# First quarters of a routed feed-forward layer reordered, and the sums of W1 blocks moved from GpSimd to VectorE

## What was changed

The kernel's first quarters are put in another order on ScalarE, VectorE and TensorE: for quarter 0, the copies of the first block product come ahead of the splits of later blocks, the block products P5 and P6 take their three passes together, ScalarE's split of the next W1 comes ahead of the last x block. The making of tables and the W2 splits of quarter 0 move behind, or into, quarter 1. GpSimd makes the W1 sums of quarters 0 to 2 alone, the first of them only after the last token selection; from the fourth quarter on VectorE makes them, at the end of the step two quarters ahead. All sums now lie in one buffer, so the second load of W2 is issued during the first stage.

```diff
-    SPLIT_W1 = [NT - 9, NT - 8, NT - 6, NT - 5]
+    SPLIT_W1 = {NT - 9: 0, NT - 8: 3}
+    FIRST_ORDER = (0, 3, 1, 2)
...
 (SyncE)
             load_w1(0, 1, 1)
+            sp.wait_ge(s_xlo, DK + 2 * (NCH - 3))
+            sp.wait_ge(s_lt, NCH - 2)
+            load_w2(1, 1)
...
-            sp.wait_ge(s_w1lo, len(GROUPS) + 3)
-            load_w2(1, 1)
...
 (GpSimd)
-            for c in range(NCH - 3):
+            for c in range(NCH - 2):
                 store_chunk(c)
-            pool.wait_ge(s_acc, NT - 12)
-            sum_w1(0)
-            ...
-            sum_w1(1)
-            store_chunk(NCH - 3)
...
             pool.wait_ge(s_zero, 1)
+            pool.wait_ge(s_sel, BATCH)
+            sum_w1(0)
...
             pool.wait_ge(s_tp, DK)
+            sum_w1(1)
             gather_quarters(1, 0)
+            sum_w1(2)
             gather_quarters(1, 1)
...
                 for q in range(QN):
-                    g = QN * e + q
-                    if 1 <= g < E * QN - 1:
-                        sum_w1(g + 1)
...
 (ScalarE: the order of quarter 0 written out)
+            for pair in range(2):
+                act.wait_ge(s_prod, 1 + pair)
+                (copy of the first product, pair)
+            first_hi(T1, ...); first_hi(B22, ...); first_hi(T2, ...)
+            (hold pair 0); first_hi(T3, ...); (hold pair 1)
+            split_w1(0, 0, 0)
+            first_hi(T4, ...)
+            relu 0; split_w1(0, 0, 1); relu 1, 2, 3; split_w1(0, 0, 2); split_w1(0, 0, 3)
+            copies(0, 1)
             for half in range(2):
                 split_w2(0, 0, half)
+            relus_and_w1(0, 1, True)
+            for half in range(2):
+                split_w2(0, 1, half)
             with act.Fori(0, E - 1) as i:
-                for u in range(1, QN + 1):
+                for u in range(2, QN + 2):
                     step(i, u)
...
 (VectorE)
                 end_fourth(u, 0)
-                if not last:
+                if u == 1:
+                    split_w2(0, 0, 0)
+                elif not last:
                     split_w1(i, u, 0)
                 dve.wait_ge(s_prod, event(i, u, P7B))
                 end_fourth(u, 1)
+                if u == 1:
+                    split_w2(0, 0, 1)
+                    split_w1(i, u, 0)
+
+            def sum_w1(i, u):
+                slot = u % 2
+                dve.wait_ge(s_stage[slot], steps(i, 0, 8) + 16 * (A_LOADS[slot] + u // 2 + 2))
+                dve.wait_ge(s_w1lo, steps(i, u + 1, len(GROUPS)) + 3)
+                (the four sums, nc.vector.tensor_tensor in place of nc.gpsimd.tensor_tensor)
...
                 for half in range(2):
                     split_w2(i, u, half)
+                if sums:
+                    sum_w1(i, u)
...
+            adds(0, 1)
+            rest_of_step(0, 1)
             make_tables()
             dve.wait_ge(s_idx, 1)
-            for half in range(2):
-                split_w2(0, 0, half)
 
             with dve.Fori(0, E - 1) as i:
-                for u in range(1, QN + 1):
+                for u in range(2, QN + 2):
...
 (TensorE, quarter 0)
-                pe.wait_ge(s_x0hi, 4)
-                multiply(P5, lower(0)[0][:, RIGHT], 0, WITH_HIGH)
-                multiply(P5, lower(0)[1][:, RIGHT], 1, WITH_HIGH)
                 pe.wait_ge(s_x0lo, 3)
-                multiply(P5, lower(0)[0][:, RIGHT], 0, WITH_LOW).then_inc(s_prod, 1)
-                multiply(P5, lower(0)[1][:, RIGHT], 1, WITH_LOW).then_inc(s_prod, 1)
+                multiply(P5, lower(0)[0][:, RIGHT], 0).then_inc(s_prod, 1)
+                multiply(P5, lower(0)[1][:, RIGHT], 1).then_inc(s_prod, 1)
```

More of the change, by code:

```diff
@@ L288, in moe_kernel, with w1_sum, w1_group @@
         x_sums = h_quart.rearrange("p (b k n) -> p b k n", b=4, k=2)
-        second_w1_sums = stage[:, 3, :, :].rearrange("p k (h n) -> p k h n", h=2)
-        def w1_sum(n, second=False):
-            return second_w1_sums[:, n, :, :] if second else w1_sums[:, n, :, :]
+        def w1_sum(n):
+            return w1_sums[:, n, :, :]
         def w1_raw(fh, kh, slot):
             return stage[:, slot, 2 * kh:2 * kh + 2, fh * TW:(fh + 1) * TW]
-        def w1_group(grp, slot, second=False):
+        def w1_group(grp, slot):
             if grp == 0:
@@ L303, in w1_group @@
                 return w1_raw(1, 1, slot)
-            both = slice(2 * (grp - 1), 2 * grp)
-            return (second_w1_sums if second else w1_sums)[:, both, :, :].rearrange("p b k n -> p (b k) n")
+            return w1_sums[:, 2 * (grp - 1):2 * grp, :, :].rearrange("p b k n -> p (b k) n")
         def x_raw(kh, th):
@@ L487, in sum_w1 @@
             def sum_w1(g):
-                slot, second = g % 2, g == 1
+                slot = g % 2
                 pool.wait_ge(s_stage[slot], 16 * (A_LOADS[slot] + g // 2 + 1))
-                if g >= 2:
-                    pool.wait_ge(s_w1lo, len(GROUPS) * (g - 1) + 3)
-                nc.gpsimd.tensor_tensor(w1_sum(0, second), w1_raw(1, 0, slot), w1_raw(1, 1, slot), ALU.add
+                if g >= 1:
+                    pool.wait_ge(s_w1lo, len(GROUPS) * (g - 1) + (4 if g == 1 else 3))
+                nc.gpsimd.tensor_tensor(w1_sum(0), w1_raw(1, 0, slot), w1_raw(1, 1, slot), ALU.add
                                         ).then_inc(s_comb, 1)
                 pool.wait_ge(s_comb, 4 * g + 1)
-                nc.gpsimd.tensor_tensor(w1_sum(1, second), w1_sum(0, second), w1_raw(0, 0, slot), ALU.subtract
+                nc.gpsimd.tensor_tensor(w1_sum(1), w1_sum(0), w1_raw(0, 0, slot), ALU.subtract
                                         ).then_inc(s_comb, 1)
-                nc.gpsimd.tensor_tensor(w1_sum(2, second), w1_raw(0, 0, slot), w1_raw(1, 0, slot), ALU.subtract
+                nc.gpsimd.tensor_tensor(w1_sum(2), w1_raw(0, 0, slot), w1_raw(1, 0, slot), ALU.subtract
                                         ).then_inc(s_comb, 1)
                 pool.wait_ge(s_comb, 4 * g + 2)
-                nc.gpsimd.tensor_tensor(w1_sum(3, second), w1_raw(0, 1, slot), w1_sum(1, second), ALU.subtract
+                nc.gpsimd.tensor_tensor(w1_sum(3), w1_raw(0, 1, slot), w1_sum(1), ALU.subtract
                                         ).then_inc(s_comb, 1)
@@ L513, in sum_x @@
                                         ).then_inc(s_tcomb, 1)
-            for c in range(NCH - 3):
+            for c in range(NCH - 2):
                 store_chunk(c)
-            pool.wait_ge(s_acc, NT - 12)
-            sum_w1(0)
-            pool.wait_ge(s_lt, NCH - 2)
-            pool.wait_ge(s_xlo, DK + 2 * (NCH - 3))
-            sum_w1(1)
-            store_chunk(NCH - 3)
             def gather_early():
@@ L653, in split_w1 @@
                 if grp in (1, 2):
-                    act.wait_ge(s_comb, steps(i, u + 1, 4) + 2 * grp)
-                nc.scalar.activation(split_part(w1s, grp, HI), w1_group(grp, slot, u == 0), ACTF.Copy
+                    act.wait_ge(s_comb, steps(i, u + 1, 4) + 2 + grp)
+                nc.scalar.activation(split_part(w1s, grp, HI), w1_group(grp, slot), ACTF.Copy
                                      ).then_inc(s_w1hi, 1)
@@ L689, in _ @@
                 if n in SPLIT_W1:
-                    if n == SPLIT_W1[2]:
+                    if SPLIT_W1[n] == 3:
                         act.wait_ge(s_lt, NCH)
                         act.wait_ge(s_xlo, DK + 2 * (NCH - 1))
-                    split_w1(0, -1, SPLIT_W1.index(n))
+                    split_w1(0, -1, SPLIT_W1[n])
+            split_w1(0, -1, 1)
+            split_w1(0, -1, 2)
             def late_first(i):
@@ L711, in first_hi @@
                 nc.scalar.activation(xes[block[0]][:, HI, block[1], :, :], source, ACTF.Copy).then_inc(s_x0hi, 1)
[L713 to L722, removed]
             def copy_first(i, u, pair):
@@ L758, in relus_and_w1, with copies @@
                     split_w1(i, u, 3)
-            def step(i, u, last=False):
+            act.wait_ge(s_tp, 2)
+            first_hi(B11, y_ps[:, 0:2, LEFT])
+            nc.scalar.activation(x_raw(0, 1), y_ps[:, 0:2, RIGHT], ACTF.Copy).then_inc(s_x0c, 1)
+            act.wait_ge(s_tp, DK)
+            first_hi(B21, y_ps[:, 2:4, LEFT])
+            nc.scalar.activation(x_raw(1, 1), y_ps[:, 2:4, RIGHT], ACTF.Copy).then_inc(s_x0r, 1)
+            for pair in range(2):
+                act.wait_ge(s_prod, 1 + pair)
+                nc.scalar.activation(upper(0)[pair][:, LEFT], lower(0)[pair][:, LEFT], ACTF.Copy).then_inc(s_copied, 1)
+            act.wait_ge(s_x0t, 1)
+            first_hi(T1, first_x_sums[:, 0, :, :])
+            act.wait_ge(s_x0r, 1)
+            first_hi(B22, x_raw(1, 1))
+            act.wait_ge(s_x0t, 2)
+            first_hi(T2, first_x_sums[:, 1, :, :])
+            act.wait_ge(s_prod, 3)
+            nc.scalar.activation(held[0], lower(0)[0][:, RIGHT], ACTF.Copy).then_inc(s_copied, 1)
+            act.wait_ge(s_x0t, 3)
+            first_hi(T3, first_x_sums[:, 2, :, :])
+            act.wait_ge(s_prod, 4)
```

(83 more changed lines are left out.)

## The program it belongs to

```python
def reference(x, cat, W, b, Wr, W1, W2):          # x is (4, 1024, 512) f32, 8 experts, W1 512x2048, W2 2048x512
    h = einsum('bsd,bdh->bsh', x, W[cat]) + b[cat][:, None, :]
    xf = h.reshape(4096, 512)
    probs = softmax(xf @ Wr); eidx = argmax(probs); p_tok = probs at eidx
    # each expert takes the first 512 tokens that chose it (rank < cap), the others are dropped
    ye = relu(xf[dispatch] @ W1) @ W2 * p_tok[dispatch]
    return x + scatter_of(ye)
```

## Where the time went without the edit

| what | value |
|---|---|
| time, median of 3 | 832.96 us |
| profiled execution's own time | 826.74 us |
| its span | 825.0 us |
| TensorE busy | 799.8 us (97%) |
| VectorE busy | 565.3 us (69%) |
| ScalarE busy | 350.8 us (43%) |
| GpSimd busy | 503.2 us (61%) |
| chain that ended last | TensorE 88%, VectorE 5%, issue 2%, DMA 2% |

### Profiler output for the unedited kernel

How to read it: one execution, slowest core, us unless ns; L and a number is a source line. 1 busy time by engine, 2 the same in 40 slices (tenths; PEclk the granted TensorE clock), 3 DMA queues, 4 the chain that set the end, 5 groups by cost and what they waited for, 6 DMA issues and landing times.

```text
span 825.0 us, 14177 instructions
## 1 busy us (share of the span) xinstructions
PE 799.8 (97%) x5255; PEld 709.4 (86%) x5255; DVE 565.3 (69%) x764; ACT 350.8 (43%) x541; POOL 503.2 (61%) x396
## 2 busy tenths in 40 slices
PE   9999986899999999999999999999999999999897
PEld 6788775899899989998889998999899899999796
DVE  5678974858775886578648865796578658876531
ACT  4323233644454444445444544454445444544420
POOL 2002527458858884887488848974897488916401
PEclk9999998899999999999999999999999999999999
DMA  8987343442544444443534264416551654161301
GB/s 289 363 301 287 115 139 130 160 154 103 175 156 151 129 146 172 140 153 114 204 133 153 70 242 146 153 55 215 185 155 51 215 185 142 66 205 63 101 1 52
DMA packets 61103, 127.20 MB, mean 154 GB/s; under 512 B 8310, under 2 KB 8310, under 8 KB 60562
## 3 DMA queue, kind: packets, MB, share of 16 engines
q1 hardware_dynamic: 47714, 95.19, 33.4%
q0 software_dynamic: 13216, 31.38, 11.3%
q10 hardware_dynamic: 144, 0.26, 0.1%
HBM read 110.13 MB, written 25.17 MB: 164 GB/s over the span
## 4 chain that ended last, share of the span: by engine, by line
PE 88%; DVE 5%; issue 2%; DMA 2%; ACT 1%; another core or an unknown queue 1%; SPq 0%; POOL 0%; DVEq 0%; POOLq 0%; ACTq 0%
PE y_ps L1446 42%; PE tp_ps L1344 19%; PE acc_ps L1344 19%; PE acc_ps L1250 4%; PE tp_ps L1250 2%; DVE xt_split L808 1%; DMA stage<-x_t 1%; PE tp_ps L1176 1%; DVE rows L837 1%; DVE w_split L922 1%; DMA early_rows<-h_rows,tok_all 1%; DVE select L891 1%; PE y_ps L1156 0%; DVE xt_split L1029 0%
## 5 line engine op out<-in xcount | busy, mean ns | idle before, releaser
L1446 PE MATMUL y_ps<-w_split,xt_split 128*128 128x512 f32 x1536 | 355.7, 391 | 0.0
L1446 PEld LDWEIGHTS y_ps<-w_split,xt_split 128*128 128x128 f32 x1536 | 287.5, 189 | 58.7
L1344 PE MATMUL tp_ps<-x_split,w_split 128*128 128x256 f32 x1344 | 189.9, 286 | 9.4 <-issue 4.7
L1344 PE MATMUL acc_ps<-x_split,w_split 128*128 128x256 f32 x1344 | 188.3, 286 | 5.0 <-DVE tp_ps L1019 1.9
L1344 PEld LDWEIGHTS tp_ps<-x_split,w_split 128*128 128x128 f32 x1344 | 175.4, 194 | 13.5 <-issue 7.2
L1344 PEld LDWEIGHTS acc_ps<-x_split,w_split 128*128 128x128 f32 x1344 | 175.5, 195 | 7.4 <-issue 4.0
L541 POOL DMA_INDIRECT rows<-h_rows,idx_all x112 | 127.2, 1136 | 46.2 <-issue 31.1
L557 POOL DMA_INDIRECT out<-rows,put_all x32 | 31.9, 997 | 121.0 <-DVE rows L1051 115.4
L928 DVE TENSOR_TENSOR w_split<-stage,w_split 128x1024 fp32r<-128x1024 f32 x64 | 92.8, 1491 | 0.3 <-ACT w_split L662 0.3
L655 ACT ACTIVATE w_split<-stage 128x1024 fp32r<-128x1024 f32 x66 | 55.6, 846 | 68.5 <-PE tp_ps L1344 37.6
L922 DVE TENSOR_TENSOR w_split<-w_sums,w_split 128x1024 fp32r<-128x1024 f32 x62 | 73.0, 1217 | 0.0
(11 more groups left out here) (181 smaller groups left out, 830.1 us busy)
## 6 DMA issues: line engine op xcount, KB each, us to landing
stage<-w SPq DMA_DIRECT2D x64, 1024.0 KB
b_rows<-x SPq DMA_DIRECT2D x8, 1024.0 KB
h_rows<-rows POOLq DMA_DIRECT2D x6, 1024.0 KB, 9.7
stage<-cond_wt SPq DMA_DIRECT2D x4, 1024.0 KB
x_more<-x_t SPq DMA_DIRECT2D x4, 1024.0 KB, 9.4
stage<-x_t SPq DMA_DIRECT2D x3, 1024.0 KB
stage<-cond_w SPq DMA_DIRECT2D x3, 1024.0 KB
h_rows<-rows SPq DMA_DIRECT2D x8, 256.0 KB, 2.0
```

What stands on the lines that cost most here:

```text
L1344: last = nc.tensor.matmul(out, w1s[wg][:, w, wb, k, f], xes[xg][:, a, xb, k, :], start=start and k == 0 and (w, a) == (HI, HI), stop=True, ...
L1446: last = nc.tensor.matmul(y_ps[:, s, :], hts[:, (q % 2) * QF + jj, a, s * P:(s + 1) * P], w2s[:, q % 2, w, jj, :], start=(q == 0 and jj == ...
```

## Expected

The prediction took TensorE as the only bound from the third step on. Its sum was 833.0 - 10 (first quarters) + 1 (delayed first W1 sums) = 824 us, range 817 to 830.

## Timing with the edit

New time over old: 1.0211, so slower.

The changed kernel took 853.78 us (median of 10, 841.12 to 869.58), the kernel before 832.33 us (median of 10, 827.57 to 834.33). The ratio is 1.0211, 95% interval 1.0163 to 1.0259. The profiled execution took 862.57 us, more than the median, so sums read from it are somewhat large.

A forecast was written before the change was run, and what follows sets the result against it.

The forecast's parts named there:

- The gain in the first quarters: First two first products: about 10 of 17.3 us lost to waits and a low clock come back.
- The cost ahead of them: First W1 sums start behind the last selection, their splits queue ahead of the last tiles' stores: 1 us of delay.
- VectorE's sums: Four operations of 0.68 us on VectorE, 2.7 us in each step, within its idle time.
- the prediction's way to the other side: VectorE's sums push adds past TensorE's need, 1.5 us in each of 7 steps, clock lower: 836 us; slower 0.07.
- GpSimd's relief: GpSimd no longer works beside W2's low halves; this does not change the TensorE bound, no term in the sum.
- The port: W2's low halves on VectorE, averaging 1.49 us, should fall without GpSimd working beside them; bound unchanged.
- The rival by the loops: Follow-up theory, no chance given: VectorE's and ScalarE's loops end at another quarter and the jump back costs the loss.

## Review

### Why the prediction was wrong

**The main cause.** Moving the W1 sums away from GpSimd took away what had held its indirect DMAs back. GpSimd then issued 16 of them in one unbroken row of 20.7 us, through the first product of an expert's second quarter, and there VectorE and ScalarE stood idle and went on 3 to 4 us late, with TensorE waiting for them. The changed kernel took 853.8 us against 832.3 before, where 824 against 833 had been forecast. With useless additions on GpSimd where its sums had been, and nothing else changed, it took 823.3 us against 833.1. With the gathers of h and x held back to the second products, and the sums still on VectorE, it took 816.1 us against 829.8. In the other direction, the kernel before with GpSimd's sums merely left out took 880.6 us against 818.8.

**The gain in the first quarters.** The prediction said that, with the engines' work in the first quarters put in a new order, about 10 of 17.3 us lost in the first two first products come back. 12.0 us came back: the two ran from 122.31 to 147.89 us instead of 122.83 to 160.37. Both the waits shrank and the lower clock went: before, the granted clock was 0.64 of full speed from 144 to 150 us; after, it is 1.00 from 123 to 165 us. That the new order of the engines did this is likely but not shown by itself. Before, GpSimd also issued 16 gathers in a row from 123.2 to 146.2 us, and two of TensorE's longest waits there, 1.78 and 2.72 us, are marked "issue", which names no engine that was waited for; after, W1 sums part that row into 128.3 to 139.4 and 146.7 to 160.3 us. No run separates the new order from this. With the W1 sums from the fourth quarter on put back on GpSimd and the rest of the change kept, the kernel took 810.4 us against 818.8, 8.4 us less: close to the 9 us that were forecast for the whole change.

**The cost ahead of them.** A delay of 1 us was set down for the first W1 sums, which now wait for the last token selection. It did not show: the first product starts at 122.31 instead of 122.83 us.

**VectorE's sums.** The prediction put them at 2.7 us a step, within VectorE's idle time. That held in the main: with the sums on VectorE and both groups of gathers held back the kernel took 816.1 us against 829.8. Late adds because of them were the prediction's way to the other side, at 836 us. They were not the cause of the loss: with VectorE's sums left out the kernel got slower still, 891.6 us against 818.8. Such waits did appear, 8.5 us over 7 experts, where useless additions ran on GpSimd beside VectorE's sums.

**GpSimd's relief: the step that failed.** The prediction said that what the other engines do beside a full TensorE can only lose time, and then that less work on GpSimd "neither changes the bound". The first half was right. The second put at nothing what GpSimd's relief would do to the time, and that is where the 48.3 us after the first quarters were lost (from the start of the first second product to the end 712.9 us, and 664.6 before): with the sums put back on GpSimd the same stretch took 660.3 us, with useless additions there 675.1. The prediction asked only what GpSimd's sums cost, and not what they kept apart. The rows for the question were in the trace before: four sums from 324.22 to 330.4 us, and right behind them a store and eight gathers, from 330.57 us, just when the second product had begun at 329.61 us. Take away 6 us in front of a row of DMAs and it moves 6 us forward, into the first product. In four experts of the kernel before, gaps of 0.30 to 0.34 us stood near the end of the other row of gathers, the one that does lie in a first product. The trace before also had the damage at a size to be seen, once, near its end, where eight indirect DMAs in a row (762.9 to 774.0 us) lay in a first product. The last DMA of that row, VectorE's late add and TensorE's wait:

```profile
772.11 1.87 POOL L549 DMA_INDIRECT out<-b_rows,drop_all  x1 [0.30 <-issue]
...
774.48 0.43 DVE L1023 TENSOR_TENSOR tp_ps<-tp_ps,m 128x256 f32<-128x256 f32 x1 [1.35 <-PE tp_ps L1344]
...
774.96 0.97 PE L1344 MATMUL tp_ps<-x_split,w_split 128*128 128x256 f32 x6 [1.87 <-DVE tp_ps L1023]
```

That first product took 13.5 us in place of 10.2, and the second product behind it 12.7 in place of 11.1. In the run with the gathers of h and x held back, the row started only behind that first product and both took the usual time, so about 5 us of what that run gains on the kernel before come from here. What 16 DMAs in a row would cost could not be read from it.

**The port.** VectorE's low halves of W2 fell from 1.49 to 1.24 us each, as forecast. The Trainium skill, page "GPSIMD Engine Reference", section "Specifications", says that GpSimd shares its SBUF interfaces with VectorE, with contention where a VectorE instruction has two SBUF inputs; these have two, and the trace agrees. It did not show in the time, as TensorE waited for these splits only once after 123 us (0.97 us, before the second product at 147.89).

**The rival by the loops.** The loops of VectorE and ScalarE end one quarter later than before. The kernel before without GpSimd's sums keeps its old loops and is slow, and the changed loops with the sums back on GpSimd took 810.4 us against 818.8, so the place of the jump alone is not the cause. The Trainium skill, page "Runtime: NRT & Kernel Launch", section "Instruction fetch mechanics", says that a taken branch can force a fetch of instructions by DMA before the engine goes on. Whether such fetches are what the row of gathers makes late cannot be told from these runs.

**What stays open.** Shown is that the position of the rows of indirect DMAs on GpSimd decides the time, in both directions, and that engines sit idle and go on late beside them. What comes late is not shown, a signal from another engine or the waiting engine's own next instruction. That it is signals alone is unlikely. In the changed kernel TensorE ran matmuls of a second product one at a time, just behind the row of 16 DMAs, though TensorE's program has no wait between the matmuls of a second product there:

```profile
247.08 0.48 PE L1486 MATMUL y_ps<-w_split,xt_split 128*128 128x512 f32 x1 [0.26 <-issue]
247.79 0.39 PE L1486 MATMUL y_ps<-w_split,xt_split 128*128 128x512 f32 x1 [0.23 <-issue]
248.49 0.39 PE L1486 MATMUL y_ps<-w_split,xt_split 128*128 128x512 f32 x1 [0.31 <-issue]
```

Also not separated is whether it takes a long row. Four x gathers alone in a first product cost nothing (kernel before, 171.8 to 176.7 us: that product took 10.2 us). Eight in a row that reached into one cost from nothing to 3.3 us in the kernel before, 12 cost 2.2 to 2.4 us in the run that held back only gathers of h, and 16 cost 2 to 12 us. But each of these rows lay elsewhere in its product too.

Nor is it shown that taking the sums off GpSimd gains anything. With them left there the rest of the change took 810.4 us, on VectorE with all gathers held back 816.1 us, but on two chips whose times for the kernel before differ as well (818.8 and 829.8 us).

### What to carry to other kernels

An engine with spare time that issues DMAs is also a clock for them: before work is taken off it, look up what it issues next, when that will now run, and whether the engines exchange signals in that stretch. Where the old place was lucky, write it down as a wait; two waits on an existing semaphore turned this change from slower than the kernel before (853.8 us against 832.3) into faster (816.1 against 829.8). Gathers belong beside the stage in which the bounding engine needs nothing from the others. And when one change has two parts, time each alone: here one part gained 8.4 us and the other lost more than that.

### What the runs showed of the hardware that was not expected

The compute engines went on 3 to 4 us late, idle, while GpSimd issued indirect DMAs back to back, one every 1.3 us. The mean load of the DMA engines does not point to want of bandwidth. The windows of the changed kernel's trace (stretch, length, PE, PEld, DVE, ACT, POOL busy, PEclk, DMA share, GB/s):

```profile
216.00:228.00 12.00, 12.00 (x70) 10.60 (x69) 11.20 (x16) 4.60 (x8) 1.41 (x2) 1.00 0.51 179
228.00:240.00 12.00, 7.52 (x55) 7.05 (x55) 3.44 (x6) 2.60 (x3) 9.26 (x10) 0.94 0.33 113
```

and of the kernel before:

```profile
330.00:342.00 12.00, 12.00 (x62) 10.20 (x61) 6.14 (x7) 3.66 (x6) 9.71 (x9) 1.00 0.64 222
```

TensorE is full at DMA shares of 0.51 and 0.64 and falls to 7.52 of 12 us at 0.33. In that stretch VectorE and ScalarE have 3.44 and 2.60 us of work. The gaps brought the clock down too: it was 0.94 of full speed there, and between 680 and 760 us, where the worst such place lies (a first product from 685.1 to 707.1 us), 0.91 in the changed kernel; in the same stretch of the kernel before it was 1.00.
